# Local and sliding attention: heads paired as p and p + 8, each pair's rows stored by twice as many transfers, second pair's stacks loaded ahead of later stores

**Profiler page.** How to read it: one execution, slowest core, us unless ns; L and a number is a source line. 1 busy time by engine, 2 the same in 40 slices (tenths; PEclk the granted TensorE clock), 3 DMA queues, 4 the chain that set the end, 5 groups by cost and what they waited for, 6 DMA issues and landing times. The chain is left out here.

```text
span 2649.5 us, 43997 instructions
## 1 busy us (share of the span) xinstructions
PE 2118.6 (80%) x15464; PEld 908.7 (34%) x15464; DVE 1837.9 (69%) x4940; ACT 1578.7 (60%) x2258; POOL 533.1 (20%) x801
## 2 busy tenths in 40 slices
PE   6387378758458699999999967837999999999585
PEld 2265145546335212222222235622222222222464
DVE  7722685432576799999999743368999999994623
ACT  3032255223235269999999943313999999999232
POOL 5165121236211100000000015530000000000263
PEclk8599689779779679999999979956999999999798
DMA  2311470211282320111011021115011011100212
GB/s 63 90 44 58 71 123 15 69 48 45 63 137 40 104 58 15 29 29 28 15 29 28 2 70 36 40 37 148 15 29 29 17 27 28 29 15 2 79 42 76
DMA packets 94264, 127.16 MB, mean 48 GB/s; under 512 B 20762, under 2 KB 72448, under 8 KB 94048
## 3 DMA queue, kind: packets, MB, share of 16 engines
q1 hardware_dynamic: 82400, 102.99, 18.0%
q0 software_dynamic: 11648, 21.36, 2.7%
HBM read 79.88 MB, written 42.40 MB: 46 GB/s over the span
## 5 line engine op out<-in xcount | busy, mean ns | idle before, releaser
L1333 DVE TENSOR_REDUCE pair_mx<-ps 128x1 f32<-128x512 f32 x1520 | 959.4, 684 | 71.7 <-PE ps L1145 69.9
L1293 ACT ACTIVATE prob<-ps 128x1024 f32<-128x1024 f32 x1024 | 987.1, 1026 | 34.3 <-PE ps L1180 19.1
L1145 PE MATMUL ps<-k_stack,q_stack 48*128 48x512 bf16 x2048 | 573.8, 402 | 31.1 <-PEq L907 13.0
L1194 PE MATMUL ps<-prob,v_head 128*32 128x512 f32 x4096 | 547.2, 606 | 1.5 <-ACT prob L1293 1.0
L1180 PE MATMUL ps<-q_stack,k_stack 51*128 51x512 bf16 x2048 | 448.1, 383 | 12.8 <-ACT prob L1293 10.4
L1145 PEld LDWEIGHTS ps<-k_stack,q_stack 48*128 48x128 bf16 x2048 | 150.0, 94 | 501.1 <-DVE pair_mx L1333 342.2
L2193 DVE TENSOR_TENSOR hid<-silu,ps 128x256 f32<-128x256 f32 (+1 forms) x190 | 87.9, 463 | 264.4 <-PE ps L2046 136.6
L1269 ACT ACTIVATE qk<-ps 128x512 f32<-128x512 f32 x264 | 157.6, 597 | 101.7 <-PE ps L1145 95.3
L1682 DVE CUSTOM_DVE_ANT_0 ps<-ps,mask 128x256 f32<-128x256 f32 (+2 forms) x512 | 179.8, 420 | 46.5 <-PE ps L1488 44.4
L1180 PEld LDWEIGHTS ps<-q_stack,k_stack 51*128 51x128 bf16 x2048 | 102.6, 94 | 295.7 <-ACT prob L1293 253.2
L2046 PE MATMUL ps<-weight_raw,block 128*128 x632 | 198.9, 439 | 0.0
(11 more groups left out here) (246 smaller groups left out, 2304.6 us busy)
## 6 DMA issues: line engine op xcount, KB each, us to landing
q_stack<-image_dram SPq DMA_DIRECT2D x88, 192.0 KB, 4.6
k_stack<-k_wide_dram SPq DMA_DIRECT2D x60, 240.0 KB, 5.5
arena<-e_rows SPq DMA_DIRECT2D x32, 256.0 KB, 4.8
k_stack<-image_dram SPq DMA_DIRECT2D x32, 192.0 KB, 4.3
image_dram<-parts SPq DMA_DIRECT2D x30, 192.0 KB, 5.4
image_dram<-parts SPq DMA_DIRECT2D x30, 128.0 KB, 5.0
k_wide_dram<-parts SPq DMA_DIRECT2D x2, 1800.0 KB, 17.4
weight_raw<-in_L_ffn_Wg_dram SPq DMA_DIRECT2D x6, 528.0 KB, 5.3
```

The lines of the kernel that those rows point to most:

```text
L1145: nc.tensor.matmul(max_bank(n), rows_of(c.q_stack, b, g, ROWS, slice(t * P, (t + 1) * P)), rows_of(c.k_rows, b, g, ROWS, slice(k * CHUNK, ...
L1194: ins = nc.tensor.matmul(out, c.v_head[:, e % 2, kb, :], unit, start=(kb == 0), stop=(kb == TILES - 1), skip_group_check=True)
L1293: nc.scalar.activation(c.prob[:, u % P_UNITS, :], c.ps[:, 2 * (u % 2) * CHUNK:2 * (u % 2) * CHUNK + UNIT], ACT.Exp, scale=scale).then_inc( ...
L1333: ins = nc.vector.reduce_max(mx[:, w:w + 1], max_bank(n), AX.X)
```

**Timings so far.**

- time, median of 3 runs: 2649.99 us (2646.63 to 2652.36)
- profiled execution, its own time: 2651.22 us
- span of the profile: 2649.5 us
- busy: PE, DVE, ACT, POOL: 80%, 69%, 60%, 20%
- local attention, heads: about 310 to 460 us of the span
- sliding attention, heads: about 726 to 860 us

**Computes.**

```python
# local (L0_attn_b): key j is seen by query i if 0 <= i - j <= 128
scores = jnp.einsum('blhd,bmhd->bhlm', q, k) * scale + bias
attn = jax.nn.softmax(scores, axis=-1)
ctx = jnp.einsum('bhlm,bmhd->blhd', attn, v).reshape(B, L, D)
...
# sliding (L1_attn_a): key j is seen by query i if 0 <= i - j < 64
valid = (idx_raw[:, None, :, None] >= 0) & (kpos <= qpos) & (qpos - kpos < WIN)
scores = jnp.where(valid[None, None], scores, -1000000000.0)
p = jax.nn.softmax(scores.reshape(B, Hn, nb, BS, nw1 * BS), axis=-1)
```

**Patch.** Pair p holds heads p and p + 8 instead of 2p and 2p + 1. The 16 rows of a pair are then no longer neighbours, so each store of 16 rows becomes two stores of 8 rows; this holds for the first pair's stores in the projection stage as well. The loads keep their number and shape. After the first pair, SyncE's queue is ordered as stores of pair 1, loads of pair 1, stores of pairs 2 and 3, where before it was stores of pairs 1 and 2, loads of pair 1, stores of pair 3. The full attention keeps its transfers.

```diff
+def pair_heads(pair):
+    return (pair, pair + PAIRS)
+
+def head_rows(head):
+    return slice(head * HD, (head + 1) * HD)
+
 def first_heads(paired):
-    return (0, 1) if paired else (0, 0)
+    return pair_heads(0) if paired else (0, 0)

 def first_rows(paired):
-    return slice(0, (max(first_heads(paired)) + 1) * HD)
+    return [head_rows(head) for head in sorted(set(first_heads(paired)))]

 def pair_rows_of(pair):
-    return slice(2 * pair * HD, 2 * (pair + 1) * HD)
+    return [head_rows(head) for head in pair_heads(pair)]

-def store_parts(c, sp, n, rows, cols, stored):
+def store_parts(c, sp, n, pieces, cols, stored):
     for part, where in enumerate((Q_SLOTS, K_SLOTS)[n]):
-        dst = image_of(c, n)[rows, where, cols]
-        src = c.parts[rows, n, part:part + 1, cols].broadcast_to((rows.stop - rows.start, dst.shape[1], cols.stop - cols.start))
-        sp.dma_start(dst, src).then_inc(stored.sem, 16)
+        for rows in pieces:
+            dst = image_of(c, n)[rows, where, cols]
+            src = c.parts[rows, n, part:part + 1, cols].broadcast_to((rows.stop - rows.start, dst.shape[1], cols.stop - cols.start))
+            sp.dma_start(dst, src).then_inc(stored.sem, 16)
...
             def load_stacks(h):
-                sp.wait_ge(*stored[h % 2].after((h + 1) // 2 * 2 * PARTS * 16))
+                sp.wait_ge(*stored[h % 2].after((h + 1) // 2 * 4 * PARTS * 16))
...
             load_first_rest(c, sp, True)
-            for h in range(1, 3):
-                store_pair(h)
+            store_pair(1)
             load_stacks(1)
+            store_pair(2)
             store_pair(3)
             for e in range(PAIRS):
                 sp.wait_ge(*rows_taken.after(e + 1))
                 store_shift(sp, e, 0)
```

More of the change, by code:

```diff
@@ L877, in first_stores @@
 def first_stores(n, paired):
-    return 2 * PARTS if n == 1 and not paired else PARTS
+    return 2 * PARTS if n == 1 or paired else PARTS
 def first_piece_of(tile):
@@ L981, in _ @@
             store_parts(c, sp, Q, rows, Q_PIECES[0], q_stored[0])
-            sp.wait_ge(*k_stored.after(PARTS * 16))
+            sp.wait_ge(*k_stored.after(len(rows) * PARTS * 16))
             for g, head in enumerate(first_heads(paired)):
                 load_piece(sp, c, K, head, 0, g, WHOLE, first_loaded[0])
-            sp.wait_ge(*q_stored[0].after(PARTS * 16))
+            sp.wait_ge(*q_stored[0].after(len(rows) * PARTS * 16))
             for g, head in enumerate(first_heads(paired)):
@@ L998, in project_stage @@
     v_taken.passed(CHUNKS)
-    k_stored.passed(PARTS * 16)
-    q_stored[0].passed(PARTS * 16)
+    k_stored.passed(len(first_rows(paired)) * PARTS * 16)
+    q_stored[0].passed(len(first_rows(paired)) * PARTS * 16)
 def load_first_rest(c, sp, paired):
@@ L1377, in _ @@
             for n in range(2):
-                store_parts(c, sp, n, slice(HD, P), (WHOLE, WIDE_KEYS)[n], stored)
+                store_parts(c, sp, n, [slice(HD, P)], (WHOLE, WIDE_KEYS)[n], stored)
             sp.wait_ge(*stored.after(2 * PARTS * 16))
@@ L1565, in load_half @@
         b = h % PAIR_STACKS
-        head = 2 * h + g
+        head = pair_heads(h)[g]
         for n, stack in enumerate((c.q_stack, c.k_stack)):
@@ L1662, in take_turned @@
                 for g in range(2):
-                    head = 2 * e + g
+                    head = pair_heads(e)[g]
                     out = c.mixed[:, :, head * HD:(head + 1) * HD].rearrange("p (k j) d -> p j k d", k=CHUNKS)
@@ L1764, in window_heads_stage @@
     for b in range(2):
-        stored[b].passed((PAIRS // 2 - (1 - b)) * 2 * PARTS * 16)
+        stored[b].passed((PAIRS // 2 - (1 - b)) * 4 * PARTS * 16)
     for b in range(PAIR_STACKS):
```

**Outcome.** Slower: a run takes 0.55% more time than it did.

| | before | after |
|---|---|---|
| median | 2649.14 us (10 runs, 2645.78 to 2655.87) | 2665.62 us (9 runs, 2658.78 to 2668.87) |
| ratio, 95% interval | | 1.0055 (1.0042 to 1.0068) |
| profiled execution, span | 2651.22, 2649.5 us | 2660.08, 2658.3 us |

The kernel is slower by 0.55%, which is 14.6 us (the two medians lie 16.5 us apart). The profiled execution of after is one of its shorter ones.

The account below looks back on a forecast made before the run. All exponentials wait for the first shift store, queued behind split stores: 328.6 + 19.6 = 348.2, 11 us later, pair 1's gain hidden. Two stages: +22 us, 2672 us, range 2644 to 2740; faster 0.2, within 0.2% 0.13, slower 0.67.

Parts of the forecast that it names:

- The gain: Local and sliding attention: pair 1's loads land about 3 us before the old 333.2, hidden behind the later first shift store.
- The later start: Just ahead of each changed stage: twelve small stores instead of six delay its start by some 2.5 us.
- The half use of the DMA engines: Split stores: an 8-row transfer seems to reach half of the engines; earlier busy shares 0.94 for 16 rows, 0.44 for 8.
- the rate of split stores: Stores of pairs 1 to 3: two halves overlap in part, 80 GB/s, 9.8 us for a pair's 768 KB instead of 6.65.
- the 11 us by which the shift store was to be late: SyncE's queue: pairs 2 and 3 stand before the first shift store, which leaves at 348.2 instead of 337.29.
- the forecast of 22 us for both stages: Local and sliding attention together: +22 us, giving 2672 us for the kernel.
- The time of 2641 us: Alternative: halves run at full 116 GB/s or better, pair 1's wait shrinks up to 7 us a stage, shift store not late.
- The later pairs: Pairs after the first ones in both stages: about 3 us of slack per pair in the queue, so they lose little.

**Why the prediction was right, and which of its terms was too large.**

**The main cause.** The kernel became slower by 0.55% because SyncE's queue, which issues in program order, must issue the stores of pairs 1, 2 and 3 before the first pair's shift rows, and these stores, cut into 8-row halves, take 24.85 us instead of 19.34 us in the local attention. Pair 1's stores also begin 2.0 us later after the stage's first store, and the waits and loads between the stores take 0.6 us more, so the queue gets to the shift store 8.1 us later. Of these, 2.9 us were hidden: in the kernel before, the queue had been free that long when the shift rows were made. So the shift store leaves 5.3 us later there (4.8 us in the sliding attention), and the first exponentials of the stage start 4 us later. Two comparisons show it. With pair 3's stores moved behind the first shift store and the next loads, the later pairs' stores and loads one step back too, and the split kept, the two stages were 15.0 us shorter and the kernel took 2653.4 us, against 2652.96 us of the kernel before. And with neighbouring heads in the changed order of the queue, 16-row stores gave 0.9994 of the time before and 8-row stores 1.0055.

**The gain was seen rightly, and it was hidden as forecast.** The prediction said that loading pair 1's stacks earlier would save about 3 us and that this would be lost behind the shift store. Pair 1's scores came 2.8 and 3.6 us earlier within the stage. Their wait fell from 12.45 to 6.85 us in the local attention, and a wait of 6.85 us for the shift rows took its place. With the new order alone, and the old 16-row stores, pair 1's scores came 5.3 us earlier in the local attention, and the kernel still took as long as before (0.9994, 0.9981 to 1.0006), since the first work on exponentials waited 5.00 us for the shift rows. The same three pairs' stores stand ahead of the shift store in both orders.

**The later start.** The start of the stage was to be delayed by 2.5 us (2.7 us in the sum), from twelve small stores instead of six. The first scores came 2.8 us later in the local and 1.6 us later in the sliding attention, and pair 1's stores began 2.0 and 0.8 us later.

**The half use of the DMA engines.** The step was that an 8-row transfer reaches half of the DMA engines. The DMA share in the stores fell from 0.94 to 0.50, and with neighbouring heads stored in halves it was 0.50 as well. The Trainium skill (DMA: Bandwidth & Descriptors, "Why a DMA increments its semaphore by 16 and not by 1") has the number of rows set how many engines a transfer is split over; these shares agree.

**The term that was mis-sized: the rate of split stores.** The prediction took 80 GB/s, 9.8 us for a pair's 768 KB, about half way between two rates of the kernel before. Measured were 8.41 us for pair 1 and 16.44 us for the next two, which is 94 and 96 GB/s; 16-row stores had 118 GB/s by the same count. That is 4.6 us less for three pairs than assumed, most of the difference between the 11 us by which the shift store was to be late and the 5.3 us by which it was. The number of issues alone does not set this pace: twelve smaller 8-row stores just ahead were issued in 4.32 us, 0.36 us each, the twelve of pair 1 in 0.70 us each. So the forecast of 22 us for both stages became 12.6 us within the stages, and 14.6 us (by the ratio) to 16.5 us (by the medians) in the kernel. The forecast 2672 us stands 6 us above the measured 2665.62 us, and direction and mechanism held. Part of that closeness is luck: 2 to 4 us of the measured loss lie outside the traced difference of the two stages. The time of 2641 us, given for halves at the full rate, lay below the range's own lower end of 2644 us; that rate did not come.

**The later pairs.** They were said to lose little. From the first exponentials to the end, the local stage lost a further 1.8 us and the sliding one 2.6 us, a third of the 12.6 us, so it was more than little. In the sliding attention pair 2's first scores waited 3.02 us for their stacks instead of 0.88 us, since these loads too stand behind the 24 stores:

```profile
761.02 0.13 PEld L1488 LDWEIGHTS ps<-k_stack,q_stack 48*128 48x128 bf16 x4 [0.88 <-DMA k_stack<-image_dram]
```

```profile
775.55 0.11 PEld L1499 LDWEIGHTS ps<-k_stack,q_stack 48*128 48x128 bf16 x4 [3.02 <-DMA k_stack<-image_dram]
```

The first line is the kernel before, the second the changed one.

**What stays open.** Why half of the engines carry four fifths of the rate (94 of 118 GB/s) was not isolated. The Trainium skill (SBUF — State Buffer, "Door 1: The DMA port swizzle") ties the rate to the ports that the partitions of a transfer reach; by its map an 8-row half reaches two ports, and the two halves of a pair reach four between them, whether the heads are neighbours or not. The nearly equal times of both kinds of pair (8.58 and 8.41 us for twelve stores) agree with that, but no run varied the number of ports alone.

**What to carry to other kernels.**

Where one queue issues everything in program order, moving one load ahead pays only until the next small transfer that an engine waits for; list what stands ahead of each, and compare the sums. Here three pairs' stores stood ahead of the shift rows in either order, so the order gave nothing, while the placement that left only two pairs ahead brought the kernel back to its old time with the split kept. When a transfer is cut into smaller ones, as here from 16 rows to 8, count the engines' share and the bytes per second both: the share alone (0.94 to 0.50) would have foretold a far larger loss than the 118 to 94 GB/s that came.

**What the runs showed that was not expected.**

Stores of 8 rows each moved 105 GB/s in a row of twelve (94 GB/s by their issue time), at a DMA share of 0.50, whereas the lone 8-row stores of the full attention's first head had moved 47 GB/s at a share of 0.44. For its share of the engines the first stretch thus moved about twice as much. Its transfers came in turn from two groups of rows, those of the second from one; but the second was short (4.5 us, six stores, three of them of 8 to 24 KB), so that the two groups are the reason is not shown. It made no difference whether the groups were neighbours (104 GB/s) or 64 partitions apart (105 GB/s).
